# One group of heads in three: ScalarE copies the attention scores out of PSUM, and VectorE takes their maxima from the copy

**Profile.** How to read it: one execution, slowest core, us unless ns; L and a number is a source line. 1 busy time by engine, 2 the same in 40 slices (tenths; PEclk the granted TensorE clock), 3 DMA queues, 4 the chain that set the end, 5 groups by cost and what they waited for, 6 DMA issues and landing times.

```text
span 1177.3 us, 17773 instructions
## 1 busy us (share of the span) xinstructions
PE 794.1 (67%) x5133; PEld 643.2 (55%) x5133; DVE 789.9 (67%) x2295; ACT 453.5 (39%) x1251; POOL 538.0 (46%) x564
## 2 busy tenths in 40 slices
PE   0205978478999837778758751249889899998520
PEld 0105347358999823344425540128888889998410
DVE  6996273865666445888866769986666657778332
ACT  2265133343444433333300330474445556665100
POOL 7873000134543074665210100477777716765365
PEclk9656995558999955766666555559999999999555
DMA  2291029601222147567540040313334324443222
GB/s 69 79 401 56 2 71 297 212 9 53 73 71 62 40 96 157 119 145 149 96 80 0 1 137 0 113 42 100 106 103 106 108 68 110 117 113 99 56 61 61
DMA packets 116600, 112.94 MB, mean 96 GB/s; under 512 B 16403, under 2 KB 102994, under 8 KB 116258
## 3 DMA queue, kind: packets, MB, share of 16 engines
q1 hardware_dynamic: 103228, 84.68, 26.0%
q0 software_dynamic: 13280, 27.13, 9.2%
HBM read 76.15 MB, written 35.57 MB: 95 GB/s over the span
## 4 chain that ended last, share of the span: by engine, by line
PE 48%; DVE 28%; POOL 7%; DMA 7%; issue 5%; ACT 3%; SPq 1%; DVEq 0%; POOLq 0%; ACTq 0%
PE ps L601 13%; PE ps L608 12%; DVE wide L1304 7%; POOL wide L833 5%; DMA wide<-xrows,holder 4%; PE ps L1880 4%; DVE bnst L921 3%; DVE wide L1189 3%; PE ps L2140 2%; PE ps L2091 2%; PE ps L2050 2%; POOL wide L840 2%; ACT wide L1678 2%; PE ps L596 1%; PE ps L2030 1%
## 5 line engine op out<-in xcount | busy, mean ns | idle before, releaser
L601 PE MATMUL ps<-wide 128*128 (+1 forms) x1580 | 243.4, 285 | 1.7 <-DVE wide L510 0.8
L608 PE MATMUL ps<-big,wide 128*128 x1568 | 232.0, 278 | 0.0
L833 POOL DMA_INDIRECT wide<-xrows,holder x189 | 181.8, 962 | 104.0 <-PE ps L596 59.8
L601 PEld LDWEIGHTS ps<-wide 128*128 128x128 f32 x1580 | 206.0, 195 | 11.5 <-issue 6.7
L568 ACT ACTIVATE wide<-ps,wide 128x128 f32<-128x128 f32 x395 | 137.3, 366 | 186.5 <-PE ps L601 185.9
L608 PEld LDWEIGHTS ps<-big,wide 128*128 128x128 f32 x1568 | 203.1, 194 | 0.1
L518 DVE TENSOR_SCALAR wide<-ps,wide 128x128 f32<-128x128 f32 x395 | 132.0, 349 | 85.6 <-PE ps L601 74.0
L1304 DVE TENSOR_REDUCE wide<-ps 125x3 f32<-125x1500 f32 (+1 forms) x96 | 143.7, 1540 | 40.1 <-PE ps L1880 39.4
L840 POOL DMA_INDIRECT wide<-results,place x128 | 126.2, 986 | 96.3 <-issue 31.4
L1880 PE MATMUL ps<-big 97*125 97x500 bf16 x256 | 105.6, 549 | 38.8 <-DVE wide L1304 33.2
L824 POOL TENSOR_SCALAR wide<-tileno,sm 125x128 f16<-125x128 f16 x64 | 40.7, 641 | 171.3 <-DVE sm L1176 146.6
(11 more groups left out here) (370 smaller groups left out, 1156.0 us busy)
## 6 DMA issues: line engine op xcount, KB each, us to landing
results<-wide SPq DMA_DIRECT2D x161, 128.0 KB, 1.8
big<-kappa SPq DMA_DIRECT2D x8, 1750.0 KB, 20.4
big<-parts SPq DMA_DIRECT2D x96, 125.0 KB, 5.1
big<-in_L_ffn_W_dram SPq DMA_DIRECT2D x10, 1024.0 KB, 8.9
big<-in_L_ffn_W_dram SPq DMA_DIRECT2D x64, 128.0 KB, 2.7
parts<-wide SPq DMA_DIRECT2D x24, 250.0 KB, 3.2
xrows<-wide SPq DMA_DIRECT2D x2, 1792.0 KB
wide<-results,place POOLq DMA_INDIRECT x192, 2.6
```

The lines of the kernel that those rows point to most:

```text
L601: last = t.matmul(ps[:, (2 if k < c.HC // 2 else 4) + u % 2, 128 * k:128 * k + 128], ring.w1[u % U][:, 128 * k:128 * k + 128], turned, sta ...
L608: last = t.matmul(ps[:, 6 + u % 2, 0:D], ring.hid[u % 2][:, 128 * k:128 * k + 128], w[:, D * k:D * k + D], start=k == 0, stop=k == c.HC - 1)
L833: gp.indirect_dma_start(ring.rows[j % RING], None, xrows[:, :], bass.IndirectOffsetOnAxis(ap=holder[:, j:j + 1], axis=0)).then_inc(S(f"row ...
```

**Old kernel.**

| | before |
| --- | --- |
| time, median of 3 runs | 1176.37 us (1172.08 to 1176.96) |
| the profiled execution: its own time, and the span in the trace | 1179.05 us, 1177.3 us |
| mean granted PE clock over the span | 0.748 |
| busy over the span: PE, DVE, ACT, POOL | 794.1, 789.9, 453.5, 538.0 us |
| the reduces of scores (L1304), 96 instructions, first to last start | 453.1 to 646.5 us |
| their busy time; DVE's idle time just before them | 143.7 us; 40.1 us |
| share of the chain that ended last: DVE L1304, PE L1880 (score matmuls) | 7%, 4% |

**Reference program.**

```python
q, k, v = proj(Wq, bq), proj(Wk, bk), proj(Wv, bv)        # (8, 8 heads, 500, 16)
K_sample = k[:, :, samp_idx, :]                           # samp_idx: 2,560 of 0..499
QKs = jnp.einsum('bhle,bhse->bhls', q, K_sample) * scale
M = QKs.max(-1) - QKs.mean(-1)
U = jnp.argmax(M, axis=-1)
q_red = jnp.take_along_axis(q, U[:, :, None, None], axis=2)
scores = jnp.einsum('bhle,bhse->bhls', q_red, k) * scale
context = jnp.einsum('bhls,bhse->bhle', jax.nn.softmax(scores, axis=-1), v)
```

**Patch.** Of every three groups the last one (2 heads, 125x1000 scores) is no longer reduced from PSUM. ACT copies its two banks, with one instruction for each, into one of two SBUF buffers `copied`; PE may then fill the banks again. DVE reduces the copy later: in its program the reduce (`maxima`) stands after the reduce of the first group of the next three and before that of the second. The first two groups of each three are reduced from PSUM as before. The four copies of batch b stand in ACT's program among its work for batch b+2. The two buffers are 2,000 columns more of `tail`; scratch tiles that are no longer used at that time share their space with them.

```diff
--- before.py
+++ after.py
@@ -314,20 +314,23 @@
         uz = take(512)
         wqT, wkT, wvT, woT = (take(128) for _ in range(4))
         wraw = take(512).rearrange("p (w d) -> p w d", w=4)
-        arow = take(512, 1).rearrange("p (w d) -> p w d", w=4)
         own16, own8 = take(8), take(8)
-        qk_bias = take(256, 1).rearrange("p (w d) -> p w d", w=2)
         bcol = take(3)
         kcol = take(8)
+        hot_lo = tbuf[:, 2816:4066].bitcast(BF16).rearrange("p (s l) -> p s l", s=20)
+        cnt = take(J, R)
+        xbar = take(B)
+        batch_row, chosen = take(1, 64), take(1, 64).bitcast(I32)
+        copied_at = tail_at
+        arow = take(512, 1).rearrange("p (w d) -> p w d", w=4)
+        qk_bias = take(256, 1).rearrange("p (w d) -> p w d", w=2)
         sidx = take(20)
         sidf, shi, slo = take(20), take(20), take(20)
         i500 = take(500)
-        hot_lo = tbuf[:, 2816:4066].bitcast(BF16).rearrange("p (s l) -> p s l", s=20)
         hot_hi = take(40).bitcast(BF16).rearrange("p (s l) -> p s l", s=20)
-        cnt = take(J, R)
         maskrow = take(250, 1).bitcast(BF16)
-        xbar = take(B)
-        batch_row, chosen = take(1, 64), take(1, 64).bitcast(I32)
+        tail_at = copied_at
+        copied = [take(2 * L, R).rearrange("p (h t) -> p h t", h=2) for _ in range(2)]
 
 
         q_parts, k_parts = (0, 0, 0, 1, 1, 2), (0, 1, 2, 0, 1, 0)
@@ -349,6 +352,10 @@
         picked = zbuf[0:64, 3808:3936]
         xsel, qsel = zbuf[:, 3936:4000], zbuf[:, 4000:4064]
         PHASES = ((0, 6), (6, B))
+        def reader_of(n):
+            b, g = divmod(n, len(GROUPS))
+            return ("copied", J * b + g // 3 + 1) if g % 3 == 2 else ("reduced", 2 * J * b + g // 3 * 2 + g % 3 + 1)
+
         LATE = {"MT": 73, "index": 74, "xsel": 77, "qsel": 78, "u": 80, "ss": 82, "att": 87, "attT": 88, "xa": 89}
 
         def phase(ph):
@@ -810,7 +817,7 @@
                 if f:
-                    pool.wait_ge(S("scores_read"), len(GROUPS) * B)
+                    pool.wait_ge(S("scores_reduced"), 2 * J * B)
                     chain = mask_views(1)["chain"].rearrange("p (e t) -> p e t", t=NT)
                     me.then(gp.memset(chain, 1.0))
                     gp.memset(chain[:, :, 0:J * SPLIT + 1:J * SPLIT], 0.0).then_inc(S("chain_ready"), 1)
@@ -1300,9 +1307,12 @@
                 for b in range(B):
                     for g, (j, lo, hi) in enumerate(GROUPS):
                         n = len(GROUPS) * b + g
-                        dve.wait_ge(S("scores_filled"), n + 1)
-                        v.tensor_reduce(out=mcol[:, j, H * b + lo:H * b + hi], in_=ps[0:R, 3 * (n % 2):3 * (n % 2) + hi - lo, 0:L],
-                                        axis=AX.X, op=ALU.max).then_inc(S("scores_read"), 1)
+                        if hi < H:
+                            dve.wait_ge(S("scores_filled"), n + 1)
+                            v.tensor_reduce(out=mcol[:, j, H * b + lo:H * b + hi], in_=ps[0:R, 3 * (n % 2):3 * (n % 2) + hi - lo, 0:L],
+                                            axis=AX.X, op=ALU.max).then_inc(S("scores_reduced"), 1)
+                        if g % 3 == 0 and n:
+                            maxima((n - 1) // 3)
                         if b + 2 < B:
                             if g == 0 and b:
                                 dve.wait_ge(S("added"), 2 * b)
@@ -1325,7 +1335,15 @@
                             take_att(me, dve, 0)
                         if n == LATE["attT"]:
                             take_attT(dve, 0)
+                maxima(J * B - 1)
                 tail(me, dve)
+
+            def maxima(m):
+
+                dve.wait_ge(S("scores_copied"), m + 1)
+                b, j = m // J, m % J
+                last = v.tensor_reduce(out=mcol[:, j, H * b + 6:H * b + 8], in_=copied[m % 2], axis=AX.X, op=ALU.max)
+                last.then_inc(S("maxima_in"), 1)
 
             def take_piece(dve, what, ph, done):
 
@@ -1753,11 +1771,26 @@
                         act.wait_ge(S("front_filled"), 5 * b + i + 1)
                         return ps[:, 6 + (5 * b + i) % 2, :]
 
+                    def copy_scores(b, j):
+                        m, n = J * b + j, len(GROUPS) * b + 3 * j + 2
+                        if m >= 2:
+                            act.wait_ge(S("maxima_in"), m - 1)
+                        act.wait_ge(S("scores_filled"), n + 1)
+                        for i in range(2):
+                            last = s.copy(copied[j % 2][:, i, :], ps[0:R, 3 * (n % 2) + i, 0:L])
+                            if i == 0:
+                                me.did(last)
+                        last.then_inc(S("scores_copied"), 1)
+
                     for b in range(B):
                         root(13 + b, b, b + 1)
+                        if b >= 2:
+                            copy_scores(b - 2, 0)
                         normalize(13 + b, b, h, x, "xa_ready")
                         p = front_bank(b, 0)
                         s.copy(xT[:, J * b:J * b + J, :], p[:, 0:L].rearrange("p (j t) -> p j t", j=J)).then_inc(S("front_read"), 1)
+                        if b >= 2:
+                            copy_scores(b - 2, 1)
                         p = front_bank(b, 1)
                         s.activation(xbar[:, b:b + 1], p[:, 0:1], ACT.Identity, scale=1.0 / NSAMP).then_inc(S("front_read"), 1)
                         p = front_bank(b, 2)
@@ -1765,6 +1798,8 @@
                         s.activation(kcol[:, b:b + 1], kcol[:, b:b + 1], ACT.Identity, bias=bcol[:, 1:2], scale=-1.0
                                      ).then_inc(S("front_read"), 1)
                         act.wait_ge(S("front_read"), 5 * b + 3)
+                        if b >= 2:
+                            copy_scores(b - 2, 2)
                         if 2 <= b < B - 1:
                             for i in range(J * FFN[0].K):
                                 n = J * FFN[0].K * (b + 1) + i
@@ -1783,9 +1818,13 @@
                         me.settle()
                         act.wait_ge(S("front_read"), 5 * b + 5)
                         act.sem_inc(S("part1_ready"), 1)
+                        if b >= 2:
+                            copy_scores(b - 2, 3)
                         act.wait_ge(S("rest_ready"), b + 1)
                         s.copy(parts[:, :, 1, :], qk_rest).then_inc(S("part2_ready"), 1)
                     for stage in range(2):
+                        for n in range(J) if stage == 0 else range(J, 2 * J):
+                            copy_scores(B - 2 + n // J, n % J)
                         n = phase(stage)[1]
                         act.wait_ge(S("nmx_ready"), stage + 1)
                         p = early_bank("ss") if stage == 0 else bank(at["ss", 0])
@@ -1874,7 +1913,8 @@
                 def scores(b, g):
                     n = len(GROUPS) * b + g
                     if n >= 2:
-                        pe.wait_ge(S("scores_read"), n - 1)
+                        reader, count = reader_of(n - 2)
+                        pe.wait_ge(S("scores_" + reader), count)
                     j, lo, hi = GROUPS[g]
                     for head in range(lo, hi):
                         last = t.matmul(ps[0:R, 3 * (n % 2) + head - lo, 0:L], stack[0:SROWS, 0, b % 2, head, R * j:R * j + R],
@@ -1891,7 +1931,6 @@
                         if b + 2 < B and g in (4, 5, 7, 8, 10):
                             front(b + 2, (4, 5, 7, 8, 10).index(g))
                         early_products(len(GROUPS) * b + g)
-                pe.wait_ge(S("scores_read"), len(GROUPS) * B)
                 filled(turn_maxima(use("MT"), 1))
                 early_piece("ctx")
                 products_ctx(early_bank("ctx"), 0).then_inc(S("front_filled"), 1)
@@ -1951,6 +1990,8 @@
 
             def turn_maxima(p, ph):
                 lo, n = phase(ph)
+                pe.wait_ge(S("scores_reduced"), J * (lo + n) // 4)
+                pe.wait_ge(S("maxima_in"), J * (lo + n) // H)
                 for j in range(J):
                     last = t.transpose(p[0:n, R * j:R * j + R], mcol[:, j, lo:lo + n], ident[0:R, 0:R])
                 return last
```

**Effect.** Change in run time: +1.2%.

The changed kernel takes 1190.79 us (median of 9 runs, 1185.1 to 1192.12), the kernel before 1174.8 us (median of 10, 1172.08 to 1178.69). The ratio is 1.0124, 95% interval 1.0104 to 1.0144: slower, by about 14.6 us (the medians differ by 16.0). The profiled execution took 1188.93 us, its span is 1187.2 us, and the mean granted clock over the span is 0.748, as before.

A forecast was written before the change was run, and what follows sets the result against it. The prediction took VectorE (DVE) to bound the score stage: 22.96 - 3.5 + 5.0 = 24.5 us a batch, 9 us over six steady batches. With 1 us for the last two, 1176.4 + 10 gives 1186 us, range 1176 to 1196.

The forecast's parts named there:

- The change takes no work from VectorE; a reduce from SBUF costs what it costs from PSUM: Score stage: VectorE keeps all its work; the 1,000-element reduce of the copy costs 1.19 us, as from PSUM.
- ACT has room for the copies, and they come in time: ACT gets eight 0.58 us copies a batch, 4.6 us more on 9.78 of 24, done before PE needs the banks.
- Four new waits a batch for a whole fill: After the second group's reduce VectorE waits for three matmuls, 1.26 us, four times a batch: about 5.0 us.
- VectorE bounds the stage, and its idle time is what could be gained: Score stage: VectorE, busy 20.35 of 24 us, bounds the 22.96 us batch; its idle 3.5 us a batch could be gained.
- Strongest way to the other side: faster reduces from SBUF and fills at the full clock: Reduces 0.7 us instead of 1.19, fills 0.8 us: batch 20.7 us, kernel 1163 us; faster by over 0.5%: 0.10.

**Why the prediction was right, and which step failed.**

The main cause: the delayed reduce was put behind the first group's reduce of the next three instead of behind the second's, so VectorE has nothing to do while PE fills the banks that the second group gave back. That wait comes four times a batch, 5.53 us together in a steady batch, where the kernel before waited 3.44 us. Ahead of two of the four places the kernel before waited about as long (1.65 and 1.37 us, now 1.60 and 1.60), for PE's fills behind its front work, which is what PE makes for batch b+2; the 2.09 us on top are nearly all ahead of the other two (1.33 and 1.00 us, where it was 0.21 and none). With each delayed reduce moved one place later and nothing else changed, the kernel took 1176.56 us against 1176.36 of before, ratio 1.0009; with every second one moved, 1182.49; with none moved, 1190.79, against 1174.8 of the kernel before in its runs.

- "The change takes no work from VectorE; a reduce from SBUF costs what it costs from PSUM": right. 1,183 ns against 1,192.
- "ACT has room for the copies, and they come in time": right. The copies take 578 ns each, VectorE waited 1.9 us for them in the whole stage, and the kernel with all copies and each delayed reduce one place later lost nothing that could be measured. That holds only with the delay: with the reduce of the copy right behind the second group of its own three, VectorE waited 27.6 us for ACT, and the kernel took 1183.03 us.
- "Four new waits a batch for a whole fill": there are four, and each lasts about a fill, but only two stand where VectorE hardly waited before; the sum is not hurt by that, as it takes all old idle time off first. Their size was taken from one fill of 1.26 us. The trace shows fills of 0.83 us at a granted clock of 0.93 and of 1.52 us at 0.50, and waits of 1.00 to 1.60 us; their sum is 5.53 us where 5.0 was said. With it the sum of the prediction, 22.96 - 3.5 + 5.53, gives 25.0 us, and the batch of those waits took 25.04; four batches averaged 24.84 us, where 24.5 was forecast. Six batches at 1.9 us more make 11.4 us where 9 were forecast, and with the last two batches the stage grew by 12.3 us where 10 were. So that term accounts for about 2.4 of the 4.6 us by which the measured growth, 14.6 us, is over the forecast 10; the rest no trace locates.
- "VectorE bounds the stage, and its idle time is what could be gained": this step failed as a statement of what bounds the kernel before, though the sum came out. The trace of the kernel before has VectorE on its chain for 12.1 of 22.96 us a batch, PE for 8.8 and ACT for 1.7. The round goes from VectorE's `scales` (0.17 us) to ACT's normalizing (1.66), to PE's front work (1.07 and 1.50), which stands in program order between two fills, and back to VectorE. The reduces that the prediction read as one run of four are only a part of it. When the wait for the fill is covered, by each delayed reduce one place later, the same round with the same lengths is on the chain, and the old idle time is back: 22.95 us a batch. With 33.2 us of VectorE's work taken out on top, by letting the delayed reduces read 2 of 500 scores, the kernel still took 1170.16 us, and a batch 22.32. VectorE was busy 20.35 of 24 us before the change, which says nothing of the order in which the engines wait for each other. The sum came out because in the changed kernel ACT's normalizing is off the chain and VectorE idles only in the four waits: 5.53 us in place of the old idle time of 3.5. The prediction did not look at whether the round would drop out, so that much of it was luck. For the kernel with each delayed reduce one place later, the same reasoning gives 22.96 - 3.5 = 19.5 us a batch, and 22.95 was measured.
- "Strongest way to the other side: faster reduces from SBUF and fills at the full clock": it did not come. The reduces are as long as before, and three of the four fills ahead of a three ran at a granted clock of 0.50 and one at 0.93; the mean granted clock in two stretches of the stage was 0.64 and 0.58.

What stays open: of the 14.6 us, 12.3 are located in the stage. The two profiled executions don't show the rest, and single runs of one kernel differ by 7 us. Which single handover of the old round is the dearest was not tried, and neither was a kernel that moves only the two delayed reduces whose waits are new.

**What to carry to other kernels.**

With two sets of buffers, work that an engine puts off must stand where it would otherwise wait: behind the read that hands back the buffers, so that it covers the refill, and not ahead of it. Here one place in the order was worth 14 us, most of it, by the waits in the traces, at those places where the engine had not been waiting anyway. And an engine that is busy 85% of a stage need not bound it: follow the chain of waits over a whole period and add it up by engine, and before work is taken from an engine, cut that work short in one run and see what the time does. Here 33 us of work were worth 6 to 8 us.

**What was not expected of the hardware.**

VectorE was busy for 20.35 of 24 us and yet, with 33.2 us of its work in the stage removed from the kernel with each delayed reduce one place later, the batch got shorter by 0.63 us only. And one group of three score matmuls took 1.52 us and, 12 us later in the same batch, 0.83 us: the granted clock was 0.50 over the first and 0.93 over the second (0.5 is 1.2 GHz, 1.0 is 2.4). The waits for a whole fill came to 1.60 and 1.00 us with it.
